# A selective scan whose C rows, and a part of its B rows, come by DMA, with 21 of 96 products on GpSimd

## The chip, the cores and the metric

The kernel runs on all eight cores of one Trainium2 chip, two of the sixteen images on each. The time is that of the slowest core in device microseconds. Every core runs the same program on its own images; the cores exchange nothing. The engines of a core are TensorE (PE), VectorE (DVE), ScalarE (ACT), GpSimd (POOL) and SyncE (SP), which here only issues DMAs. Each engine takes its instructions in order and waits for others by semaphores.

## The reference

Four blocks follow one another on an input of 16 x 32 x 32 x 96 in float32: focal modulation with an MLP, a gated convolution block, a selective scan in four directions, and shifted-window attention with an MLP. Only the third is touched by the change. In short:

```python
xs = cross_scan(x)            # 4 directions of the 32 x 32 image, L = 1024 steps, 96 channels each
proj = x_proj_weight @ xs     # per direction: 12 rows for dt, 16 rows B, 16 rows C
dt = softplus(dt_projs_weight @ proj[:12] + dt_projs_bias)
# for state n of 16, direction k, channel d, step t:
h[t] = exp(dt[t] * A[d, n]) * h[t-1] + dt[t] * xs[t] * B[k, n, t]
y[t] = sum over n of h[t] * C[k, n, t]  (+ D * xs[t])
out = layer_norm(sum of the four directions, flipped back)
```

B and C of a direction and a state are one row of 1024 values that all 96 channels share.

## The kernel before

**Tiles.** The scan works on tiles of 128 partitions by 1024 steps: four directions (DIRS) by 32 channels. A unit is one block of 32 channels of one image (three blocks, DB; two images; six units) and has 16 tiles, one for each state (NS). The 96 tiles (TILES96) run in order, t = 16 u + n for unit u and state n.

**A tile, engine by engine.** TensorE's `fill` (L1222) spreads the B row of each direction to its 32 partitions by a product with a 0/1 matrix and leaves it in one of two PSUM tiles (`inputs`); it waits until the scan two tiles back has read that tile. ScalarE's `step` (L1357) makes exp(dt * a) (`decay`, three buffers). VectorE's `times_b` (L1398, instruction at L1403) multiplies dx by the B tile in PSUM, and `scan` (L1405, L1409) runs the recurrence into one of seven `state` buffers (RING). GpSimd's `step` (L1457, L1463) multiplies the state by the C tile (`c_rep`, 16 tiles of an image, kept for its three units). TensorE's `summation` (L1210, L1219) adds the weighted states of a unit in PSUM (`ysum`), in the order of `summed_at`: three tiles behind, with the first sums of a unit held back until ScalarE has taken out the sum of the unit before (DRAIN_AT, RESUME_AT).

**Turns.** What else TensorE makes goes through two half-bank PSUM buffers (`bounce`), in an order written out in `bounce_plan`, and ScalarE takes it out two tiles later: the spread C rows ("C"), dt before its softplus ("raw", n = 6), xs (n = 8, 9), the B and C projection of the second image ("split"), and the sums over directions ("merge", "tokens"). TensorE is in order: in tile t it issues `fill(t + 1)`, the turns of t, then the sum.

**Rows for the spread.** The projection (`rest`, 128 rows: four directions by 16 B and 16 C) is split into three bfloat16 parts (two GpSimd operations at L1447 and L1451), stored to DRAM and loaded again as `rows` (`regroup`, L1153), 96 partitions a group of eight states. For the first six states of the first image the spread takes fp32 rows of `rest` instead (`pick`, L1174).

**SyncE** stores and regroups the first image's parts, loads the constants of the window stage, then waits for the second image's parts and regroups them.

Of the kernel before, what the change touches and what calls it, by code (L numbers as in the profile page):

```python
# [9 lines left out]
F32 = mybir.dt.float32  # L10
# [754 lines left out]
def gated_convs(nc, d, k, x, gg, yT, gt, tw, tw_loaded, sc):  # L765


    with nc.cleanup_on_exit(), ExitStack() as ctx:  # L768
# [42 lines left out]
        with nc.Block() as block:  # L811
            @block.sync
            def _(sp):
# [4 lines left out]
                sp.dma_start(sc.pick[:, 0:2 * DIRECT, :], d["pick"]).then_inc(sc.loaded, 16)  # L818
# [191 lines left out]
DIRECT = 6  # L1010
SPLIT_AT = (0, 1)
RAW_AT, XS_AT = 6, (8, 9)
C_AT = 36
MERGE_AT, TOKENS_AT = (10, 14), (4, 5)
LAST_MERGE_AT = (8, 9)
DRAIN_AT, RESUME_AT = 5, 4
PER_IMAGE = DB * NS
BIAS_AT = PER_IMAGE + 4
# [18 lines left out]

def bounce_plan():
# [7 lines left out]
    for m in range(B):  # L1046
        for n in range(NS):
            for h in range(2):
                put(n - AHEAD if m == 0 else (m - 1) * PER_IMAGE + C_AT + n, "C", m, n, h)
# [45 lines left out]
def summed_at(t):  # L1095

    u, n = t // NS, t % NS
    held = range(NS * u, NS * u + RESUME_AT - 2)
    if u and n < RESUME_AT:
        return [s for s in (t - 3,) if s < NS * u]  # L1100
    if u and n == RESUME_AT:
        return list(held)
    return [t - 3] if t >= 3 else []
# [6 lines left out]
def scan_tiles(ph, sc):  # L1110
# [7 lines left out]
    t.rows = sb("rows", [SROWS, B, 2 * NS // GROUP, L], BF16)  # L1118
# [4 lines left out]
def selective_scan(nc, block, ph, d, k, x, sc, win, banks):  # L1123
# [28 lines left out]
    def _(sp):  # L1152
        def regroup(m):  # L1153
# [4 lines left out]
            for g in (0, 2, 1, 3):  # L1158
                sp.dma_start(rows[:, m, g, :], d["parts"][m].rearrange("a (o g i) l -> g (a o) i l", o=DIRS, i=GROUP)[g]).then_inc(rows_loaded[m][g], 16)

        regroup(0)
        win.load_constants(sp, d)
        regroup(1)

    @block.tensor
    def _(pe):
# [55 lines left out]
        def fill(t):  # L1222
# [3 lines left out]
            for h in range(2):  # L1226
                last = spread(inputs[t % 2][:, half(h)], u // DB, n, 0, h, t < DIRECT)
            last.then_inc(b_full, 1)

        def turn(number, kind, m, n, h):  # L1230
# [4 lines left out]
            elif kind == "C":  # L1235
                spread(out[:, :], m, n, 1, h, m == 0 and n < DIRECT).then_inc(full, 1)
# [48 lines left out]
        def epilogue():  # L1285
            for t in range(TILES96, TILES96 + 3):
# [20 lines left out]
    def _(act):  # L1307
# [49 lines left out]
        def step(t):  # L1357
# [39 lines left out]
    def _(dve):  # L1397
        def times_b(t):  # L1398
# [764 lines left out]
```

## Time and profile before

| | us |
|---|---|
| three runs | 786.20, 791.62, 793.13; median 791.62 |
| the profiled execution | 787.67 |
| its span, first to last instruction of the slowest core (core 7) | 785.9 |
| spans of the other cores | 776.6 to 782.1 |
| the scan in it: first product to end of the last scan | 275.1 to 636.5 |

The page and all rows below are of core 7 of the profiled execution; times in them count from the start of its span. Names such as s_state, s_banks and s_c_rep are tiles of the scan; s_banks is all of PSUM. "xN" counts instructions; an fp32 matmul of 512 columns shows as two of them. The bracket at the end of a row of the order of time is the engine's idle time ahead of it and what ended it. Shares of DMA are of the core's 16 DMA engines; a packet is one piece that one of them moves, and a transfer ends on each engine that takes part with a small packet that raises the semaphore.

### The profile page before, as it was taken

To read this page: it belongs to the slowest core of one execution; us is meant where nothing else is said; L and a number is where in the kernel's file an instruction comes from. 1 tells how busy PE (TensorE), PEld (TensorE's weight loads), DVE (VectorE), ACT (ScalarE), POOL (GpSimd) and SP (SyncE) were. 2 spreads that over 40 slices of the span, in tenths; PEclk is the share of its full clock that TensorE was granted. 3 is DMA by queue.
4 is the path that set the end of the run, shared out by engine and by line. 5 is a ranking of instruction groups with operands and counts; after the bars stand their busy time and mean duration, and the time that the engine had idled before them with its cause. 6 is when DMAs were issued, how large, how long until landed. Compare 5 with 4: busy or idle time off the path is not lost.

```text
span 785.9 us, 10787 instructions; the slowest of 8 cores (776.6 to 785.9 us)
## 1 busy us (share of the span) xinstructions
PE 641.0 (82%) x4314; PEld 338.0 (43%) x4314; DVE 540.7 (69%) x786; ACT 321.9 (41%) x464; POOL 315.6 (40%) x172
## 2 busy tenths in 40 slices
PE   0956479998738899979859979999869989798885
PEld 0655356665528343323323323223223237556664
DVE  3549635421484188898998899989999872866532
ACT  1258013321380477645346664335333401444341
POOL 4024022210000075768865767756776542221001
PEclk9975569985967799998999999999998998959969
DMA  7720340000103030001100000000001000000000
GB/s 160 212 51 4 90 141 1 0 1 18 48 5 79 0 105 1 0 1 40 40 1 1 0 0 1 1 1 1 0 0 26 1 0 1 2 1 12 12 1 20
DMA packets 18915, 21.20 MB, mean 27 GB/s; under 512 B 14841, under 2 KB 16082, under 8 KB 17938
## 3 DMA queue, kind: packets, MB, share of 16 engines
q1 hardware_dynamic: 18866, 20.52, 10.0%
q8 instruction: 34, 0.56, 0.3%
q14 instruction: 15, 0.12, 0.1%
HBM read 16.55 MB, written 3.96 MB: 26 GB/s over the span
## 4 chain that ended last, share of the span: by engine, by line
PE 38%; DVE 15%; issue 10%; ACT 3%; POOL 1%; DVEq 0%; ACTq 0%
PE s_banks L1219 12%; DVE s_banks L1403 6%; PE s_banks L1183 6%; PE s_banks L1201 4%; PE s_banks L1178 3%; DVE s_state L1409 3%; PE s_banks L1174 2%; PE s_banks L1717 1%; PE s_banks L1690 1%; PE s_banks L197 1%; PE s_banks L1711 1%; DVE s_c_rep L153 1%; ACT s_c_rep L1309 1%; DVE w_peak L1850 1%; PE s_banks L1661 1%
## 5 line engine op out<-in xcount | busy, mean ns | idle before, releaser
L1463 POOL TENSOR_TENSOR s_state<-s_state,s_c_rep 128x1024 f32<-128x1024 f32 x95 | 226.0, 2381 | 113.4 <-DVE s_state L1409 112.1
L1409 DVE TENSOR_TENSOR_SCAN s_state<-s_decay,s_banks 128x1024 f32<-128x1024 f32 x96 | 219.5, 2287 | 3.6 <-ACT s_decay L1309 0.3
L1219 PE MATMUL s_banks<-s_state,ident 128*128 128x512 f32 x384 | 189.5, 621 | 0.0
L1309 ACT ACTIVATE s_decay<-s_dt,s_a_neg 128x1024 f32<-128x1024 f32 x96 | 109.4, 1146 | 100.2 <-DVE s_state L1409 100.0
L1403 DVE TENSOR_TENSOR s_banks<-s_dx,s_banks 128x1024 f32<-128x1024 f32 x96 | 116.5, 1213 | 27.8 <-PE s_banks L1178 21.0
L1219 PEld LDWEIGHTS s_banks<-s_state,ident 128*128 128x128 f32 x384 | 73.2, 197 | 111.3 <-issue 88.9
L1178 PE MATMUL s_banks<-s_rows,s_sel 96*128 96x512 bf16 x232 | 67.1, 389 | 36.8 <-DVE s_state L1409 36.8
L1178 PEld LDWEIGHTS s_banks<-s_rows,s_sel 96*128 96x128 bf16 x232 | 20.3, 99 | 101.1 <-DVE s_state L1409 63.5
L145 POOL TENSOR_TENSOR w_w_n_rstd<-w_w_n_var,minus_half 128x4 f32<-128x4 f32 x12 | 12.2, 1014 | 75.9 <-DVE w_w_n_var L140 75.9
L1309 ACT ACTIVATE s_c_rep<-s_banks 128x512 f32<-128x512 f32 x64 | 35.0, 591 | 16.3 <-PE s_banks L1178 11.5
L1447 POOL TENSOR_TENSOR s_left<-s_rest,s_part 128x1024 f32<-128x1024 f32 x2 | 4.3, 2130 | 81.1 <-ACT s_part L1309 81.1
L416 DVE COPY b_lev<-b_gel 32x512 f32<-32x512 f32 x51 | 30.4, 596 | 9.3 <-ACT b_gel L473 8.5
L1201 PE MATMUL s_banks<-scan_y,ident 128*32 128x512 f32 x96 | 30.7, 860 | 0.0
L253 PE MATMUL b_ps<-b_lev,tw_chunk 96*32 96x64 f32 (+1 forms) x768 | 21.7, 308 | 10.8 <-DVE b_lev L416 6.7
L253 PEld LDWEIGHTS b_ps<-b_lev,tw_chunk 96*32 96x32 f32 (+1 forms) x768 | 20.1, 170 | 12.2 <-issue 7.6
L1183 PE MATMUL s_banks<-scan_xT,ident 96*32 96x512 f32 x96 | 23.7, 827 | 1.9 <-ACT s_c_rep L1309 1.9
L197 PE MATMUL s_banks<-ident 128*128 128x128 f32 x144 | 24.8, 305 | 0.0
L1183 PE MATMUL s_banks<-scan_xT,scan_wc 96*32 96x512 f32 x96 | 22.3, 855 | 2.9 <-PEq L768 2.0
L145 POOL TENSOR_TENSOR c_c_n_rstd<-c_c_n_var,minus_half 128x4 f32<-128x4 f32 x8 | 8.1, 1018 | 39.3 <-DVE c_c_n_var L140 39.3
L197 PEld LDWEIGHTS s_banks<-ident 128*128 128x128 f32 x144 | 22.5, 222 | 2.8 <-issue 2.7
L1174 PE MATMUL s_banks<-s_rest,scan_y 128*128 128x512 f32 x48 | 21.3, 596 | 2.1 <-ACT s_c_rep L1309 1.3
L1690 PE MATMUL s_banks<-s_c_rep 96*96 96x512 f32 x32 | 21.9, 772 | 0.9 <-ACT s_c_rep L1792 0.9
(221 smaller groups left out, 917.9 us busy)
## 6 DMA issues: line engine op xcount, KB each, us to landing
tw_chunk<-in_tw SPq DMA_DIRECT2D x5, 1152.0 KB, 16.1
tw_chunk<-in_tw SPq DMA_DIRECT2D x2, 1536.0 KB, 26.1
scratch_parts<-s_part SPq DMA_DIRECT2D x2, 768.0 KB, 3.5
s_rows<-scratch_parts SPq DMA_DIRECT2D x8, 192.0 KB
x<-in_x SPq DMA_DIRECT2D x2, 384.0 KB, 3.9
scratch_mix<-b_acc SPq DMA_DIRECT2D x3, 256.0 KB, 3.0
mix_sum<-scratch_mix SPq DMA_DIRECT2D x3, 256.0 KB, 3.9
scan_y<-in_pick SPq DMA_DIRECT2D x1, 768.0 KB, 5.2
```

What stands on the lines that cost most here:

```text
L197: nc.tensor.matmul(bank[:, 0:P], ident[:, :], ident[:, :], start=True, stop=True)
L253: last = nc.tensor.matmul(out[c * H:(c + 1) * H, g * B * W:(g + 1) * B * W], tile[:, ch, :], src[0:rows, ch, :, n * step:n * step + W], st ...
L416: last = copy(*spread_copy(lev[level + 1], gel[level], bank, c, s, FOCAL[level + 1][0] // 2))
L1174: return nc.tensor.matmul(out, sc.pick[:, DIRECT * kind + n, :], rest[:, half(h)], start=True, stop=True)
L1178: return nc.tensor.matmul(out, sel[:, n % GROUP, :], rows[:, m, g, half(h)], start=True, stop=True)
L1183: last = nc.tensor.matmul(out[quadrant(o), :], weights(o), scan_half(xT[:, m], o, h), start=True, stop=True)
L1201: last = nc.tensor.matmul(out[rows, :], k.ident[:, quadrant(o)], scan_half(y[:, b, :], o, h), start=False, stop=(o == DIRS - 1))
L1219: last = nc.tensor.matmul(ysum[:, half(h)], k.ident[:, :], state[:, t % RING, half(h)], start=(n == 0), stop=(n == NS - 1))
L1309: return nc.scalar.activation(dst, src, *a, **kw)
L1403: nc.vector.tensor_tensor(inputs[t % 2][:, :], dx[:, u % 2, :], inputs[t % 2][:, :], ALU.mult).then_inc(multiplied, 1)
L1409: nc.vector.tensor_tensor_scan(state[:, t % RING, :], decay[:, t % DECAYS, :], inputs[t % 2][:, :], 0.0, ALU.mult, ALU.add).then_inc(scann ...
L1463: nc.gpsimd.tensor_tensor(state[:, t % RING, :], state[:, t % RING, :], c_rep[:, n, :], ALU.mult).then_inc(weighted, 1)
```

## The change

- Of the 96 products of dx with B, 21 move from VectorE to GpSimd: tiles 11, 15, ... 91 (`by_pool`). For such a tile TensorE fills nothing. SyncE loads the B rows from DRAM into one of two SBUF tiles (`b_rep`), each row to its 32 partitions, issued 7 tiles ahead (`B_LEAD`) once the scan of the buffer's last user is done. GpSimd multiplies it by dx in place, 3 tiles ahead (`PRODUCT_LEAD`) of its weighting. ScalarE writes that tile's exponential to the free PSUM tile, after the scan two tiles back, and the scan reads that as its factor and b_rep as its term.
- `rest` of both images is stored to DRAM in fp32 (`store_rows`), which is where the rows are loaded from. All C tiles but the first two of the first image come from there by DMA into `c_rep` (`load_c`), so 60 of the 64 C turns go, and only B rows are regrouped. The second image's C tiles are loaded as the last unit of the first image has used each slot.
- The sums are made four tiles behind instead of three (`LAG`); the held sums and the drain move one tile on.
- The window stage's constants are loaded at tile 16, the second image's store and regroup begin at tile 20.

```diff
@@ -1008,13 +1008,16 @@
+C_DIRECT = 2
...
-C_AT = 36
...
-DRAIN_AT, RESUME_AT = 5, 4
+DRAIN_AT, RESUME_AT = 6, 5
...
+B_LEAD, PRODUCT_LEAD, LAG = 7, 3, 4
+B_RING = 2
+ROWS_AT, C_AT = NS + 4, PER_IMAGE - NS + 4
@@ -1035,6 +1038,15 @@
+def by_pool(t):
+    return t % 4 == 4 - 1 and DIRECT + 2 <= t < TILES96 - 1
+def of_pool(t):
+    return sum(by_pool(s) for s in range(t + 1))
 def bounce_plan():
@@ -1043,10 +1055,9 @@
-    for m in range(B):
-        for n in range(NS):
-            for h in range(2):
-                put(n - AHEAD if m == 0 else (m - 1) * PER_IMAGE + C_AT + n, "C", m, n, h)
+    for n in range(C_DIRECT):
+        for h in range(2):
+            put(n - AHEAD, "C", 0, n, h)
     for v in range(1, UNITS):
@@ -1095,12 +1106,12 @@
-    held = range(NS * u, NS * u + RESUME_AT - 2)
+    held = range(NS * u, NS * u + RESUME_AT - LAG + 1)
     if u and n < RESUME_AT:
-        return [s for s in (t - 3,) if s < NS * u]
+        return [s for s in (t - LAG,) if s < NS * u]
     if u and n == RESUME_AT:
...
-    return [t - 3] if t >= 3 else []
+    return [t - LAG] if t >= LAG else []
@@ -1115,7 +1126,8 @@
-    t.rows = sb("rows", [SROWS, B, 2 * NS // GROUP, L], BF16)
+    t.rows = sb("rows", [SROWS, B, NS // GROUP, L], BF16)
+    t.b_rep = sb("b_rep", [P, B_RING, L])
@@ -1134,12 +1146,15 @@
-    rows_loaded = [[ph.sem(f"rows_loaded{m}{g}") for g in range(2 * NS // GROUP)] for m in range(B)]
...
+    rows_loaded = [[ph.sem(f"rows_loaded{m}{g}") for g in range(NS // GROUP)] for m in range(B)]
+    c_loaded = [ph.sem(f"c_loaded{n}") for n in range(NS)]
+    b_loaded = [ph.sem(f"b_loaded{n}") for n in range(B_RING)]
+    b_slot = lambda t: (of_pool(t) - 1) % B_RING
@@ -1150,17 +1165,50 @@
     @block.sync
     def _(sp):
+        def store_rows(m):
+            if m:
+                sp.wait_ge(evacuated, use_number("split", m, 0, 1) + 1)
+            else:
+                sp.wait_ge(rest_ready, 2)
+            sp.dma_start(d["rows"][m].rearrange("o n l -> (o n) l"), rest[:, :]).then_inc(rest_stored, 16)
+            sp.wait_ge(rest_stored, 16 * (m + 1))
+        def load_c(m, n):
+            sp.dma_start(c_rep[:, n, :], d["rows"][m, :, NS + n].unsqueeze(1).broadcast_to([DIRS, 32, L])).then_inc(c_loaded[n], 16)
+        def load_b(t):
+            used = [s for s in range(t) if by_pool(s) and b_slot(s) == b_slot(t)]
+            if used:
+                sp.wait_ge(scanned, used[-1] + 1)
+            sp.dma_start(sc.b_rep[:, b_slot(t), :], d["rows"][t // PER_IMAGE, :, t % NS].unsqueeze(1).broadcast_to([DIRS, 32, L])).then_inc(
+                b_loaded[b_slot(t)], 16)
         def regroup(m):
...
-            for g in (0, 2, 1, 3):
+            for g in range(NS // GROUP):
...
+        store_rows(0)
+        for n in range(C_DIRECT, DIRECT):
+            load_c(0, n)
...
-        win.load_constants(sp, d)
-        regroup(1)
+        for t in range(TILES96):
+            if by_pool(t + B_LEAD):
+                load_b(t + B_LEAD)
+            if t + DIRECT < NS:
+                load_c(0, t + DIRECT)
+            if t == NS:
+                win.load_constants(sp, d)
+            if t == ROWS_AT:
+                store_rows(1)
+                regroup(1)
+            if 0 <= t - C_AT < NS:
+                sp.wait_ge(weighted, PER_IMAGE - NS + t - C_AT + 1)
+                load_c(1, t - C_AT)
@@ -1169,10 +1217,11 @@
-        def spread(out, m, n, kind, h, early):
-            if early:
-                return nc.tensor.matmul(out, sc.pick[:, DIRECT * kind + n, :], rest[:, half(h)], start=True, stop=True)
-            g = kind * NS // GROUP + n // GROUP
+        def pick(out, slot, h):
+            return nc.tensor.matmul(out, sc.pick[:, slot, :], rest[:, half(h)], start=True, stop=True)
+        def spread(out, m, n, h):
+            g = n // GROUP
             if h == 0:
@@ -1224,7 +1273,8 @@
             for h in range(2):
-                last = spread(inputs[t % 2][:, half(h)], u // DB, n, 0, h, t < DIRECT)
+                out = inputs[t % 2][:, half(h)]
+                last = pick(out, n, h) if t < DIRECT else spread(out, u // DB, n, h)
@@ -1233,7 +1283,7 @@
             elif kind == "C":
-                spread(out[:, :], m, n, 1, h, m == 0 and n < DIRECT).then_inc(full, 1)
+                pick(out[:, :], DIRECT + n, h).then_inc(full, 1)
             elif kind == "split":
@@ -1270,7 +1320,7 @@
         def step(t):
-            if t + 1 < TILES96:
+            if t + 1 < TILES96 and not by_pool(t + 1):
@@ -1283,7 +1333,7 @@
         def epilogue():
-            for t in range(TILES96, TILES96 + 3):
+            for t in range(TILES96, TILES96 + LAG):
                 for s in summed_at(t):
@@ -1312,10 +1362,9 @@
             if kind == "C":
-                if m:
-                    act.wait_ge(weighted, m * PER_IMAGE - NS + n + 1)
...
             elif kind == "split":
+                act.wait_ge(rest_stored, 16 * m)
@@ -1328,6 +1377,7 @@
             elif kind == "merge":
...
+                act.wait_ge(rest_stored, 16 * B)
@@ -1361,9 +1411,9 @@
-            wait_earlier(act, scanned, t - DECAYS + 1)
+            wait_earlier(act, scanned, t - 1 if by_pool(t) else t - DECAYS + 1)
...
-            out(dt[:, u % 2, :], decay[:, t % DECAYS, :], ACT.Exp, scale=a_neg[:, index:index + 1]).then_inc(exp_ready, 1)
+            out(dt[:, u % 2, :], inputs[t % 2][:, :] if by_pool(t) else decay[:, t % DECAYS, :], ACT.Exp, scale=a_neg[:, index:index + 1]).then_inc(exp_ready, 1)
             if t == 0:
@@ -1399,15 +1449,19 @@
             if n == 0:
...
-            dve.wait_ge(b_full, t + 1)
+            dve.wait_ge(b_full, t + 1 - of_pool(t))
...
         def scan(t):
-            dve.wait_ge(multiplied, t + 1)
+            if by_pool(t):
+                dve.wait_ge(pool_multiplied, of_pool(t))
+                factor, term = inputs[t % 2], sc.b_rep[:, b_slot(t)]
+            else:
+                dve.wait_ge(multiplied, t + 1 - of_pool(t))
+                factor, term = decay[:, t % DECAYS], inputs[t % 2]
...
-            nc.vector.tensor_tensor_scan(state[:, t % RING, :], decay[:, t % DECAYS, :], inputs[t % 2][:, :], 0.0, ALU.mult,
-                                         ALU.add).then_inc(scanned, 1)
+            nc.vector.tensor_tensor_scan(state[:, t % RING, :], factor, term, 0.0, ALU.mult, ALU.add).then_inc(scanned, 1)
@@ -1426,7 +1480,8 @@
         for t in range(TILES96):
-            times_b(t)
+            if not by_pool(t):
+                times_b(t)
@@ -1454,10 +1509,21 @@
+        def times_b(t):
+            pool.wait_ge(b_loaded[b_slot(t)], 16 * ((of_pool(t) - 1) // B_RING + 1))
+            if t % NS < PRODUCT_LEAD:
+                pool.wait_ge(dx_ready, t // NS + 1)
+            product = sc.b_rep[:, b_slot(t)]
+            nc.gpsimd.tensor_tensor(product, dx[:, t // NS % 2, :], product, ALU.mult).then_inc(pool_multiplied, 1)
         def step(t):
...
-            if u % DB == 0:
-                pool.wait_ge(evacuated, use_number("C", u // DB, n, 1) + 1)
+            if by_pool(t + PRODUCT_LEAD):
+                times_b(t + PRODUCT_LEAD)
+            if t < C_DIRECT:
+                pool.wait_ge(evacuated, use_number("C", 0, n, 1) + 1)
+            elif u % DB == 0:
+                pool.wait_ge(c_loaded[n], 16 if n < C_DIRECT else 16 * (u // DB + 1))
             if t < TILES96 - 1:
@@ -1965,6 +2031,7 @@
+    d["rows"] = nc.dram_tensor("scratch_rows", [B, DIRS, 2 * NS, L], F32, kind="Internal").ap()
```

The matrices for `pick` shrink to six B and two C slots (their load from 768 to 512 KB), and a DRAM scratch `rows` of [image, direction, 32, 1024] in fp32 is added.

## Rows read from the trace of the kernel before

**Rows 1.** Head of the page of the profiled execution.

```profile
span 785.9 us, 10787 instructions; the slowest of 8 cores (776.6 to 785.9 us)
```

**Rows 2.** Groups by line, 275 to 637 us: busy us, mean ns; idle before.

```profile
L1463 POOL TENSOR_TENSOR s_state<-s_state,s_c_rep 128x1024 f32<-128x1024 f32 x95 | 226.0, 2381 | 113.4 <-DVE s_state L1409 112.1 <-ACT s_dt L1309 1.1
L1409 DVE TENSOR_TENSOR_SCAN s_state<-s_decay,s_banks 128x1024 f32<-128x1024 f32 x96 | 219.5, 2287 | 3.6 <-ACT s_decay L1309 0.3
...
L1403 DVE TENSOR_TENSOR s_banks<-s_dx,s_banks 128x1024 f32<-128x1024 f32 x96 | 116.5, 1213 | 27.8 <-PE s_banks L1178 21.0 <-PE s_banks L1174 6.5
L1309 ACT ACTIVATE s_decay<-s_dt,s_a_neg 128x1024 f32<-128x1024 f32 x96 | 109.4, 1146 | 100.2 <-DVE s_state L1409 100.0
```

**Rows 3.** Order of time, VectorE: start us, duration us, instruction, idle before it.

```profile
275.12 1.23 DVE L1403 TENSOR_TENSOR s_banks<-s_dx,s_banks 128x1024 f32<-128x1024 f32 x1 [2.15 <-PE s_banks L1174]
...
281.74 1.23 DVE L1403 TENSOR_TENSOR s_banks<-s_dx,s_banks 128x1024 f32<-128x1024 f32 x1 [2.83 <-PE s_banks L1174]
...
325.76 1.21 DVE L1403 TENSOR_TENSOR s_banks<-s_dx,s_banks 128x1024 f32<-128x1024 f32 x1
...
339.54 1.21 DVE L1403 TENSOR_TENSOR s_banks<-s_dx,s_banks 128x1024 f32<-128x1024 f32 x1
340.79 2.29 DVE L1409 TENSOR_TENSOR_SCAN s_state<-s_decay,s_banks 128x1024 f32<-128x1024 f32 x1
342.99 1.21 DVE L1403 TENSOR_TENSOR s_banks<-s_dx,s_banks 128x1024 f32<-128x1024 f32 x1
...
353.33 1.21 DVE L1403 TENSOR_TENSOR s_banks<-s_dx,s_banks 128x1024 f32<-128x1024 f32 x1
...
410.85 1.21 DVE L1403 TENSOR_TENSOR s_banks<-s_dx,s_banks 128x1024 f32<-128x1024 f32 x1
...
501.59 1.23 DVE L1403 TENSOR_TENSOR s_banks<-s_dx,s_banks 128x1024 f32<-128x1024 f32 x1 [0.66 <-PE s_banks L1178]
...
533.96 1.21 DVE L1403 TENSOR_TENSOR s_banks<-s_dx,s_banks 128x1024 f32<-128x1024 f32 x1
```

**Rows 4.** Order of time, TensorE, around 355 us and at the end of the scan.

```profile
353.47 1.03 PE L1178 MATMUL s_banks<-s_rows,s_sel 96*128 96x512 bf16 x2 [2.57 <-DVE s_state L1409]
354.30 6.29 PE L1219 MATMUL s_banks<-s_state,ident 128*128 128x512 f32 x8
...
363.10 3.72 PE L1183 MATMUL s_banks<-scan_xT,scan_wc 96*32 96x512 f32 x16
...
631.41 8.75 PE L1219 MATMUL s_banks<-s_state,ident 128*128 128x512 f32 x20
```

**Rows 5.** Order of time, GpSimd, and VectorE's additions at 474 us.

```profile
330.62 4.66 POOL L1463 TENSOR_TENSOR s_state<-s_state,s_c_rep 128x1024 f32<-128x1024 f32 x2
...
474.67 1.95 DVE L1543 TENSOR_TENSOR w_bias<-w_bias,w_mask 128x384 f32<-128x384 f32 x4
...
474.79 4.04 POOL L1463 TENSOR_TENSOR s_state<-s_state,s_c_rep 128x1024 f32<-128x1024 f32 x1 [1.09 <-DVE s_state L1409]
```

**Rows 6.** Order of time, ScalarE and SyncE's DMA issues, 273 to 287 us.

```profile
273.00 1.06 ACT L1309 ACTIVATE s_part<-s_rest 128x1024 bf16<-128x1024 f32 x1 [1.84 <-DVE s_rest L1425]
...
279.70 0.38 SPq L1156 DMA_DIRECT2D scratch_parts<-s_part  x1
283.21 3.63 SPq L1159 DMA_DIRECT2D s_rows<-scratch_parts  x4
```

**Rows 7.** DMA, 280 to 284 us; 40 slices of throughput, packets, busy share.

```profile
GB/s 0 0 0 0 0 61 266 369 410 410 389 328 389 430 389 369 389 389 369 410 389 348 389 369 369 369 205 62 0 0 0 0 0 0 0 0 0 0 0 0
DMA packets 400, 0.79 MB, mean 197 GB/s; under 512 B 16, under 2 KB 16, under 8 KB 400
...
q1 hardware_dynamic: 400, 0.79, 52.8%
```

**Rows 8.** DMA, 374 to 380 us: the four loads of rows, second image.

```profile
DMA packets 432, 0.79 MB, mean 131 GB/s; under 512 B 48, under 2 KB 48, under 8 KB 432
...
q1 hardware_dynamic: 432, 0.79, 42.9%
```

**Rows 9.** DMA, 39.8 to 41.8 us: the second store of the gates.

```profile
DMA packets 132, 0.02 MB, mean 8 GB/s; under 512 B 132, under 2 KB 132, under 8 KB 132
```

More of the change, by code:

```diff
@@ L817, in _ @@
                     sp.dma_start(dst[:, :], d[name]).then_inc(sc.loaded, 16)
-                sp.dma_start(sc.pick[:, 0:2 * DIRECT, :], d["pick"]).then_inc(sc.loaded, 16)
+                sp.dma_start(sc.pick[:, 0:DIRECT + C_DIRECT, :], d["pick"]).then_inc(sc.loaded, 16)
                 sp.dma_start(sc.sel_f32, d["sel"].rearrange("p n m -> p (n m)")).then_inc(sc.loaded, 16)
@@ L1136, in selective_scan @@
     names = ("sel_ready", "a_exp", "a_ready", "filled", "full", "evacuated", "dt_ready", "xs_ready", "dx_ready", "high_ready", "left_ready",
-             "mid_ready", "parts_ready", "exp_ready", "b_full", "multiplied", "scanned", "weighted", "last_weighted", "skip_ready", "summed",
-             "y_ready", "y_last_ready", "ds_ready", "parts_stored", "split_done", "raw_done", "xs_done", "rest_ready")
+             "mid_ready", "parts_ready", "exp_ready", "b_full", "multiplied", "pool_multiplied", "scanned", "weighted", "last_weighted", "skip_ready", "summed",
+             "y_ready", "y_last_ready", "ds_ready", "parts_stored", "rest_stored", "split_done", "raw_done", "xs_done", "rest_ready")
     (sel_ready, a_exp, a_ready, filled, full, evacuated, dt_ready, xs_ready, dx_ready, high_ready, left_ready,
-     mid_ready, parts_ready, exp_ready, b_full, multiplied, scanned, weighted, last_weighted, skip_ready, summed,
-     y_ready, y_last_ready, ds_ready, parts_stored, split_done, raw_done, xs_done, rest_ready) = map(ph.sem, names)
-    rows_loaded = [[ph.sem(f"rows_loaded{m}{g}") for g in range(2 * NS // GROUP)] for m in range(B)]
+     mid_ready, parts_ready, exp_ready, b_full, multiplied, pool_multiplied, scanned, weighted, last_weighted, skip_ready, summed,
+     y_ready, y_last_ready, ds_ready, parts_stored, rest_stored, split_done, raw_done, xs_done, rest_ready) = map(ph.sem, names)
+    rows_loaded = [[ph.sem(f"rows_loaded{m}{g}") for g in range(NS // GROUP)] for m in range(B)]
+    c_loaded = [ph.sem(f"c_loaded{n}") for n in range(NS)]
+    b_loaded = [ph.sem(f"b_loaded{n}") for n in range(B_RING)]
+    b_slot = lambda t: (of_pool(t) - 1) % B_RING
     quadrant = lambda o: slice(32 * o, 32 * o + 32)
@@ L2113, in lay_out @@
         put(name, v[C:], 1)
-    wbc, sel, pick = np.zeros((C, P), f), np.zeros((3, DIRS, GROUP, GROUP, P), f), np.zeros((P, 2, DIRECT, P), f)
+    wbc, sel, pick = np.zeros((C, P), f), np.zeros((3, DIRS, GROUP, GROUP, P), f), np.zeros((P, DIRECT + C_DIRECT, P), f)
     xp, dp = np.zeros((RANK, DIRS, C), f), np.zeros((RANK, DIRS, C), f)
@@ L2120, in lay_out @@
         wbc[:, r0:r0 + 2 * NS] = proj[RANK:].T
-        for kind in range(2):
-            for n in range(DIRECT):
-                pick[r0 + NS * kind + n, kind, n, r0:r0 + 32] = 1.0
+        for n in range(DIRECT):
+            pick[r0 + n, n, r0:r0 + 32] = 1.0
+        for n in range(C_DIRECT):
+            pick[r0 + NS + n, DIRECT + n, r0:r0 + 32] = 1.0
         for n in range(GROUP):
@@ L2136, in lay_out @@
         "ltpe": ltpe_bands(),
-        "wbc": wbc, "xp": xp, "dp": dp, "pick": pick.reshape(P, 2 * DIRECT, P), "ds4": p["L2_conv_Ds"].reshape(DIRS, C).T, "sel": sel.reshape(SROWS, GROUP, P),
+        "wbc": wbc, "xp": xp, "dp": dp, "pick": pick, "ds4": p["L2_conv_Ds"].reshape(DIRS, C).T, "sel": sel.reshape(SROWS, GROUP, P),
         "lnw": p["L2_conv_ln_weight"][None], "lnb": p["L2_conv_ln_bias"][None],
```

## The prediction

> **What bounds the kernel now.** The page first: the span is 785.9 us [rows 1], the profiled execution took 787.67 us. The change touches only the scan, so the next view is the groups of that stretch, 275 to 637 us [rows 2]. VectorE is busy 219.5 us with 96 scans (L1409) and 116.5 us with 96 products of dx with B (L1403), and sits idle 27.8 us ahead of the products, nearly all of it for TensorE. GpSimd is busy 226.0 us and waits 112.1 us for VectorE's scans: it follows. The order of time shows the pace [rows 3]: a tile whose inputs are ready takes 3.45 us from product to product (339.54 to 342.99), 1.25 us of it until the scan starts and 2.20 us from there. Below, S(t) is the end of the scan of tile t, about where the next product starts: S15 is 339.5, S19 353.3, S35 410.9, S59 501.6, S67 534.0 [rows 3]. 96 tiles at 3.45 us are 331 us; the stretch has some 30 us more. So VectorE is the bound, and TensorE sets the pace where it has more than its usual work: a sum costs 1.75 us (the last five are one run of 8.75 us), the turn for the raw dt 3.7 us [rows 4].
>
> **What the change removes.** Product and wait of 21 tiles (11, 15, ... 91) leave VectorE; such a tile takes 2.20 us, 1.25 less. For 16 of them VectorE sets the pace: 20.0 us. The other five (59, 63, 67, 71, 91) lie among merges and turns that keep TensorE busy; there only the fill that TensorE saves counts, some 0.5 us each: 2.5 us. 60 of 64 C turns go. The first 12 products span 50.6 us (275.12 to 325.76), 9.3 more than 12 x 3.45; 3.2 of it is the second tile's start (281.74), which stays, and the other 6.1 I put to the C turns and give back. In tiles 36 to 47 they share two bounce buffers with the other turns: 2.5 us by judgement, 0 to 5. ScalarE's 60 copies were beside other work (it idles 100.0 us for the scans [rows 2]): nothing.
>
> **What it adds on the engines.** The exponential of such a tile goes to PSUM and waits for the scan two tiles back instead of three: 1.15 us of work in a window of 3.45, hidden; without that cover up to 21 x 1.15 = 24 us. The scan still has one input in PSUM, so I keep 2.29 us. The held sums move one tile on: from S(4) of a unit TensorE has a fill, two sums, the raw turn, a sum and a fill, 9.9 us, where VectorE then needs 3.45 + 3.45 + 2.20 = 9.1 us. That is 0.8 us a unit, and up to 4 if the passes are slow, as after the idle 2.57 us at 353.47, where eight took 6.29 us [rows 4]. Four units, set against like stalls of now: 1.5 us. Sums four tiles behind leave six after the last fill, not five: 1.75 us more, on the path.
>
> GpSimd gets 21 more operations of 2.33 us (two in 4.66 us [rows 5]). A unit of 16 tiles needs 21 of them, 49 us, against VectorE's 12 x 3.45 + 4 x 2.20 = 50.2 us. It just fits; in the unit with the two operations of the split it falls some 3 us behind, within what the sums allow. On the engines alone the sum is 20.0 + 2.5 + 6.1 + 2.5 - 1.5 - 1.75 = 27.9 us less: an execution of 760 us.
>
> **What it adds on the queue, which decides.** 51 loads of 512 KB bring C and B rows; the source of each is one row for each of 4 directions, repeated 32 times. The trace shows how many DMA engines a transfer gets. The store of the parts covers 128 partitions: 384 packets of data and 16 small ones, one from each engine [rows 7]. The four loads of rows have a source whose outer dimension is 12 (3 parts by 4 directions) and go to 96 partitions: 48 small packets, 12 a load [rows 8]. The store of the gates has 4 rows outside: 128 packets of data and 4 small [rows 9]. So the number is the common divisor of both outer dimensions, up to 16; for 4 and 128 it is 4, and 32 packets of 4 KB stand on each of four engines. No row shows whether two loads share their four; I take it that they do and queue up.
>
> The Trainium skill has both in "DMA: Bandwidth & Descriptors", under "Why a DMA increments its semaphore by 16 and not by 1": the count divides both sides' outermost size that isn't 1, and on this kind of queue the lowest-numbered engines are taken. By that rule, the trace agrees with 16, 12 and 4.
>
> Length L of a load: the store kept 16 engines busy 52.8% of 4 us for 0.79 MB [rows 7], 23.4 GB/s an engine; 524,288 B on four take 5.6 us. The loads of rows (2 KB packets, from DRAM) kept them busy 42.9% of 6 us [rows 8], 19.1 GB/s: 6.9 us. The store's best slice, 430 GB/s over 16, gives 4.9 us. I take 5.6, as in 4 KB packets what each costs on top weighs less than in 2 KB.
>
> First image, in SP's order: rest is ready at 273.0 [rows 6]. Its store takes 1.4 us and, as for the parts (issued 279.70, moving from 281.0), 1.3 us until it starts; with the next issue the load for C2 starts at 277.2. Four loads; behind them the parts (2.1 us an engine); two loads of rows at 0.9 us an issue [rows 6] and their landing, with the start of the next 3.3 us; then C6 to C9, B11, C10 to C13, B15, C14, C15, B19, 13 loads. B19 lands at 282.6 + 17 L = 377.8. GpSimd works in order: it waits for B11 ahead of weighting tile 8, for B15 ahead of 12, for B19 ahead of 16, and behind it wait TensorE's sums and the tile's scan. Product and scan add 2.36 + 2.29: S19 = 287.3 + 17 L = 382.5, where it was 353.3. Inside this the loads of rows make tile 6 start some 4 us late, covered by the wait for B11. Then GpSimd's arrears set the pace: 18 operations at 2.35 us to the product of tile 31 (the split's two and one for dx among them), 42.2 us, and four tiles of 12.6 to S35: 54.8 us, 57.5 now.
>
> Second image: from S35, 1.2 us to start, the queue has B43, C0 to C3, B47, C4 to C7, B51, C8 to C11, B55, C12 to C15, B59: 21 loads, 118 us, where the scans need some 80. The C rows are in time, 12 tiles ahead; the B rows stand behind them. S59 = S35 + 1.2 + 21 L + 4.7 = 348 + 38 L = 560.8, now 501.6: 59.2 us late. After it a B comes every four tiles only. TensorE has merges behind it, so S59 to S67 takes 3.6 us less than now; tiles 68 to 72 give nothing; 73 to 87 have four short tiles and less stall, 5.2; the last merges 0.5; the end 1.75 more: 7.6 less. Sum: 787.7 + 59.2 - 7.6 = 839.3. The profiled execution is 3.95 us under the median of the three runs; by the ratio, 843.
>
> Moved on SP: the windows' constants now stand behind the wait for B19's buffer and are read at tile 52, nothing; the second image's store of rest and parts (waiting for GpSimd's split) has only B31 behind it, with 15 us to spare. ScalarE's wait for the stored rest comes 16 tiles after that store: nothing. If these covers were gone, each costs one transfer, 3 to 7 us.
>
> **Rivals.** (1) The loads use all 16 engines, or another four each: L is 1.4 us, or four overlap. Nothing waits and the engines' sum holds, 760, by the ratio 764. For it: that loads share engines is not in a row. Against it: three transfers of three shapes keep the divisor. (2) Four engines, but faster than any row: S59 would be 509.2 and the time that of now at L = 4.24; the best slice gives 4.9. (3) Loads in time, and GpSimd the bound: beside VectorE's four additions with two SBUF inputs one of its operations took 4.04 us [rows 5]. If the scan from b_rep and a GpSimd operation met so, its 115 operations from tile 8 on would pass the 330 us that these tiles take now at 2.86 us each; at 3.1 us the time is 816. Against it: the scan keeps one input in PSUM, and beside such scans the mean is 2.38 [rows 2].
>
> **How the numbers follow.** The forecast's mechanism has 0.84, (1) 0.11, (2) 0.03, (3) 0.02. The likeliest gives 843. Its ends are L = 4.9 (812.7, by the ratio 817) and L = 6.9 (888.7, by the ratio 893); 0.1 us of L is 3.8 us. The range is 815 to 892 and leaves (1) out. One per cent, 7.9 us, is what a measurement of this kernel can tell from no change. Faster 0.11, same 0.03, slower 0.86.
>
> **What would show it.** DMA share near 0.25 at some 90 GB/s from 277 to 378 us, and again for 118 us; 132 packets a load, 4 of them small; GpSimd idle for the DMA into b_rep ahead of the products of 11, 15, 19, 51, 55, 59, and VectorE's scans there idle for GpSimd; GpSimd's operations still 2.36 us; 75 products on VectorE; six sums in a row at the end. Wrong would be loads in short bursts at a share near 1 and a VectorE without long gaps, which is (1), or a GpSimd without idle time, which is (3).

## The result, and the profile of the changed kernel

The changed kernel took 848.16 us (median of 4 runs, 842.34 to 860.76), the kernel before 792.16 beside it: ratio 1.070, 95% interval 1.062 to 1.078. Some executions of a kernel are in a slower state, so the ratios here are of the others alone, while the times are medians over all; it matters for e2, where six of ten executions, the profiled one too, were slow and the other four have a median of 787.4 us. The changed kernel's profiled execution took 842.34 us. The head of its page answers to [rows 1]:

```profile
span 840.5 us, 10484 instructions; the slowest of 8 cores (828.1 to 840.5 us)
```

Groups by line, 280 to 690 us, core 5; they answer to [rows 2]:

```profile
L1529 POOL TENSOR_TENSOR s_state<-s_state,s_c_rep 128x1024 f32<-128x1024 f32 x95 | 222.2, 2362 | 44.0 <-DVE s_state L1464 27.0 <-DMA s_c_rep<-scratch_rows 16.9
...
L1464 DVE TENSOR_TENSOR_SCAN s_state<-s_decay,s_banks 128x1024 f32<-128x1024 f32 x75 | 171.5, 2287 | 6.0 <-issue 3.2 <-ACT s_decay L1359 0.3
L1453 DVE TENSOR_TENSOR s_banks<-s_dx,s_banks 128x1024 f32<-128x1024 f32 x75 | 90.9, 1212 | 32.4 <-PE s_banks L1227 27.2 <-PE s_banks L1221 5.0
...
L1517 POOL TENSOR_TENSOR s_b_rep<-s_dx,s_b_rep 128x1024 f32<-128x1024 f32 x21 | 49.5, 2356 | 72.6 <-DMA s_b_rep<-scratch_rows 72.6
...
L1464 DVE TENSOR_TENSOR_SCAN s_state<-s_banks,s_b_rep 128x1024 f32<-128x1024 f32 x21 | 47.8, 2276 | 63.3 <-POOL s_b_rep L1517 60.8 <-PE s_banks L1268 2.5
```

The work itself went as the diff says: 75 products and 21 scans with the new inputs, each as long as before, and GpSimd's operations no slower. What is new is idle time in a row: GpSimd waits 72.6 us for loads of B, and VectorE's 21 scans wait 60.8 us for GpSimd. Where, VectorE's order of time tells; it answers to [rows 3]:

```profile
311.89 1.23 DVE L1453 TENSOR_TENSOR s_banks<-s_dx,s_banks 128x1024 f32<-128x1024 f32 x1 [7.75 <-PE s_banks L1227]
...
340.50 2.29 DVE L1464 TENSOR_TENSOR_SCAN s_state<-s_banks,s_b_rep 128x1024 f32<-128x1024 f32 x1 [8.58 <-POOL s_b_rep L1517]
...
365.98 2.29 DVE L1464 TENSOR_TENSOR_SCAN s_state<-s_banks,s_b_rep 128x1024 f32<-128x1024 f32 x1 [12.85 <-POOL s_b_rep L1517]
...
381.93 2.29 DVE L1464 TENSOR_TENSOR_SCAN s_state<-s_banks,s_b_rep 128x1024 f32<-128x1024 f32 x1 [3.33 <-POOL s_b_rep L1517]
...
508.48 2.29 DVE L1464 TENSOR_TENSOR_SCAN s_state<-s_banks,s_b_rep 128x1024 f32<-128x1024 f32 x1 [12.85 <-POOL s_b_rep L1517]
...
533.95 2.29 DVE L1464 TENSOR_TENSOR_SCAN s_state<-s_banks,s_b_rep 128x1024 f32<-128x1024 f32 x1 [7.73 <-POOL s_b_rep L1517]
...
559.77 2.29 DVE L1464 TENSOR_TENSOR_SCAN s_state<-s_banks,s_b_rep 128x1024 f32<-128x1024 f32 x1 [13.19 <-POOL s_b_rep L1517]
```

These are tiles 6, 11, 15, 19, 51, 55 and 59. From 11 to 15, from 51 to 55 and from 55 to 59 it is 25.5 to 25.8 us, five loads (four of C, one of B) of 5.1 us. GpSimd's order of time shows what the scan of tile 11 waits for, its product with B:

```profile
338.13 2.34 POOL L1517 TENSOR_TENSOR s_b_rep<-s_dx,s_b_rep 128x1024 f32<-128x1024 f32 x1 [12.92 <-DMA s_b_rep<-scratch_rows]
```

The DMA of core 1 from 320 to 360 us shows the same load:

```profile
DMA  2222222222222222222222222222222222222222
...
DMA packets 1036, 4.12 MB, mean 103 GB/s; under 512 B 31, under 2 KB 31, under 8 KB 1036
```

A flat share of a quarter, 103 GB/s, so 524,288 B in 5.1 us, and four small packets a load: four of 16 engines.

First products start at 271 to 281 us, core by core, in either kernel, so the table counts from the end of scan 0: median over eight cores of the end of scan t, in us, worked out from the order of time of each run (the experiments' columns are used below).

```
scan    before  after   e1      e2      e3      e4      g1      g2      g3      f1      f2      f4      f5
5        21.8    20.3    20.2    20.2    20.2    20.2    20.2    20.2    20.2    20.2    20.2    20.2    20.2
11       46.9    59.5    47.1    48.7    65.2    49.5    55.6    53.4    47.2    59.6    45.6    39.6    40.6
19       74.5   100.9    72.1    74.1   103.7    75.9   108.7    80.9    74.7   101.1    70.6    65.7    67.4
27      103.0   137.4   105.7   109.8   140.9   111.6   145.2   125.8   109.2   130.1    96.9    93.6    92.9
35      130.6   162.5   130.8   134.8   165.9   136.7   170.2   153.4   136.8   155.1   121.9   118.6   119.7
47      178.4   202.1   170.5   175.7   205.3   176.1   209.7   198.2   181.2   195.4   162.8   158.6   157.6
51      192.1   227.2   183.0   188.2   222.4   188.6   222.3   212.0   195.0   219.9   175.3   171.2   170.1
55      207.9   252.6   201.5   206.5   245.7   204.4   239.1   227.7   210.7   245.3   193.8   183.7   183.4
59      221.9   278.7   214.6   220.8   269.9   217.2   252.0   242.7   225.6   271.4   206.7   198.2   197.8
67      255.0   307.4   246.7   250.4   298.2   248.6   303.1   275.8   258.7   300.4   238.2   232.7   232.3
95      357.7   405.0   343.7   347.1   395.4   345.5   402.6   378.3   361.3   397.5   335.1   329.5   329.5
```

### The profile page after: what moved, and what is told of

Same layout as the page of the kernel before. It is cut to its first block, busy times and chain, and to the rows that moved or that the text cites. A ratio compares the mean times of both kernels' runs of the same rounds, so it can differ in the third digit from the quotient of the medians.

```text
span 840.5 us, 10484 instructions; the slowest of 8 cores (828.1 to 840.5 us)
## 1 busy us (share of the span) xinstructions
PE 634.6 (76%) x4204; PEld 336.3 (40%) x4204; DVE 518.0 (62%) x765; ACT 290.1 (35%) x404; POOL 359.9 (43%) x193
## 4 chain that ended last, share of the span: by engine, by line
PE 22%; issue 12%; DVE 12%; DMA 9%; SPq 6%; POOL 6%; ACT 2%; DVEq 0%; POOLq 0%; ACTq 0%
PE s_banks L1268 7%; DMA s_b_rep<-scratch_rows 6%; SPq L1178 5%; POOL s_state L1529 4%; DVE s_state L1464 4%; DVE s_banks L1453 3%; PE s_banks L1250 3%; DMA scratch_parts<-s_part 3%; PE s_banks L1232 2%; PE s_banks L1783 2%; PE s_banks L197 1%; SPq L1184 1%; PE s_banks L1777 1%; PE s_banks L1227 1%; POOL s_b_rep L1517 1%
## 5 line engine op out<-in xcount | busy, mean ns | idle before, releaser
L1268 PE MATMUL s_banks<-s_state,ident 128*128 128x512 f32 x384 | 199.4, 655 | 7.5 <-ACT scan_y L1359 7.5
L1464 DVE TENSOR_TENSOR_SCAN s_state<-s_decay,s_banks 128x1024 f32<-128x1024 f32 x75 | 171.5, 2287 | 6.0 <-issue 3.2
L1268 PEld LDWEIGHTS s_banks<-s_state,ident 128*128 128x128 f32 x384 | 78.0, 210 | 131.1 <-issue 102.3
L1359 ACT ACTIVATE s_decay<-s_dt,s_a_neg 128x1024 f32<-128x1024 f32 x75 | 85.1, 1144 | 103.5 <-DVE s_state L1464 103.3
L1227 PE MATMUL s_banks<-s_rows,s_sel 96*128 96x512 bf16 x138 | 48.2, 436 | 86.4 <-DVE s_state L1464 76.6
L1453 DVE TENSOR_TENSOR s_banks<-s_dx,s_banks 128x1024 f32<-128x1024 f32 x75 | 90.9, 1212 | 32.4 <-PE s_banks L1227 27.2
L1464 DVE TENSOR_TENSOR_SCAN s_state<-s_banks,s_b_rep 128x1024 f32<-128x1024 f32 x21 | 47.8, 2276 | 63.3 <-POOL s_b_rep L1517 60.8
L1517 POOL TENSOR_TENSOR s_b_rep<-s_dx,s_b_rep 128x1024 f32<-128x1024 f32 x21 | 49.5, 2356 | 72.6 <-DMA s_b_rep<-scratch_rows 72.6
L1227 PEld LDWEIGHTS s_banks<-s_rows,s_sel 96*128 96x128 bf16 x138 | 12.1, 103 | 134.5 <-DVE s_state L1464 97.8
L1359 ACT ACTIVATE s_banks<-s_dt,s_a_neg 128x1024 f32<-128x1024 f32 x21 | 23.5, 1120 | 98.5 <-DVE s_state L1464 98.5
L253 PEld LDWEIGHTS b_ps<-b_lev,tw_chunk 96*32 96x32 f32 (+1 forms) x768 | 20.6, 172 | 12.1 <-issue 7.4
```

The lines of the kernel that those rows point to most:

```text
L253: last = nc.tensor.matmul(out[c * H:(c + 1) * H, g * B * W:(g + 1) * B * W], tile[:, ch, :], src[0:rows, ch, :, n * step:n * step + W], st ...
L1227: return nc.tensor.matmul(out, sel[:, n % GROUP, :], rows[:, m, g, half(h)], start=True, stop=True)
L1268: last = nc.tensor.matmul(ysum[:, half(h)], k.ident[:, :], state[:, t % RING, half(h)], start=(n == 0), stop=(n == NS - 1))
L1359: return nc.scalar.activation(dst, src, *a, **kw)
L1464: nc.vector.tensor_tensor_scan(state[:, t % RING, :], factor, term, 0.0, ALU.mult, ALU.add).then_inc(scanned, 1)
L1517: nc.gpsimd.tensor_tensor(product, dx[:, t // NS % 2, :], product, ALU.mult).then_inc(pool_multiplied, 1)
```

## The experiments

All of them change the changed kernel. **e1 to e4: the number of engines.** The rows are stored in several copies, so that the source of a load has 4, 8 or 16 outermost rows:

```diff
-            sp.dma_start(d["rows"][m].rearrange("o n l -> (o n) l"), rest[:, :]).then_inc(rest_stored, 16)
+            for o in range(DIRS):
+                sp.dma_start(d["rows"][m, o].rearrange("c n l -> n c l"), rest[quadrant(o), :].unsqueeze(1).broadcast_to([32, COPIES, L])).then_inc(
+                    rest_stored, 16)
...
+        def copies_of(m, row, count):
+            return d["rows"][m, :, 0:count, row].rearrange("o c l -> (o c) l").unsqueeze(1).broadcast_to([DIRS * count, 32 // count, L])
...
-            sp.dma_start(c_rep[:, n, :], d["rows"][m, :, NS + n].unsqueeze(1).broadcast_to([DIRS, 32, L])).then_inc(c_loaded[n], 16)
+            sp.dma_start(c_rep[:, n, :], copies_of(m, NS + n, C_COPIES)).then_inc(c_loaded[n], 16)
```

and the loads of B likewise. COPIES, B_COPIES, C_COPIES are 4, 4, 4 in e1; 2, 2, 2 in e2; 4, 4, 1 in e3; 4, 1, 4 in e4.

> The rows are stored four times, so that the source of each load has 16 outermost rows instead of 4; the loads bring the same bytes to the same tiles at the same places of the queue. If the loads on four shared engines are what costs (my theory): 16 engines each take an eighth of a partition set, a load takes 1.4 to 2 us instead of 5.1, the DMA share is near 1 in bursts, GpSimd no longer waits for B of tiles 15, 19, 51, 55, 59, and the engines' sum holds: 762 to 770 us (760 by the ratio 764, and up to 4 us for the longer store ahead of the first C). If it is GpSimd with 21 more operations, or their meeting with VectorE: nothing changes but the transfers, 835 to 850 us. If it is the lower TensorE clock of the stretch: the same, 835 to 850.

Measured: 780.47 us, ratio 0.989 (0.984 to 0.995). The DMA of core 1 from 315 to 340 us:

```profile
DMA  9899999999998999999994167951000000000000
...
DMA packets 1147, 4.15 MB, mean 166 GB/s; under 512 B 135, under 2 KB 135, under 8 KB 1147
```

Some 17 small packets a load, all engines busy, then nothing. GpSimd's wait for B:

```profile
POOL s_b_rep L1523 <- DMA s_b_rep<-scratch_rows: 1.7, 1, 1.7
```

It fell from 72.6 to 1.7 us, and 8% of the time with it, while GpSimd still makes its 21 products: the four engines were the cost. The granted clock of TensorE from 275 to 637 us was 0.97 before, 0.86 after and 0.94 here, so this run alone does not separate the clock from the waits. But VectorE waited for TensorE 34.9 us in the changed kernel (32.4 ahead of products, 2.5 ahead of scans) and 27.8 before [rows 2], which leaves the clock a few us of the 47. The time is not the 762 to 770 expected; the engines' sum falls short, below.

> The rows are stored twice: 8 outermost rows, so 8 engines and a load of 2.55 us. If a load's length decides by its sum over the queue (theory): at 2.55 us B of tile 19 would be there at 326 us, 27 ahead of its need, and 21 loads of the second image take 54 us where the scans have 80; nothing waits, 762 to 772 us, the same as with 16. If the cost goes with the load's length in proportion (latency of each load on the path): half of the loss of after against 16 engines remains, 800 to 808 us.

Measured: 796.67 us, ratio 0.998 (0.993 to 1.002). A load took 2.6 us (205 GB/s at 322 to 334 us on core 1) but 4.2 us later on the same core (126 GB/s, 470 to 500 us), where 21 loads, 88 us, just fill the scans' time (35 to 59: 86.0). "Nothing waits" was wrong, and the forecast time was missed. GpSimd waited for B on every core, 5.3 to 8.0 us on five of them and more on the other three; of core 7, the slowest:

```profile
POOL s_b_rep L1523 <- DMA s_b_rep<-scratch_rows: 38.3, 6, 10.0
```

The proportional rival asked for half of the 61.3 us that scan 95 loses from e1 to the changed kernel; the median core lost 3.4, the two latest (cores 0 and 7) 18.1 and 20.6. It falls, but eight engines have no reserve.

> Only the 21 loads of B on 16 engines, those of C on four. If the loads share engines and queue in order (theory), B still stands behind C: 14 loads of C at 5.1 us and three of B at 1.6 put B of tile 19 at 359 us instead of 375, and 16 of C and five of B in the second image take 90 us instead of 107: 805 to 820 us. If only B's own transfer is the cost (it has five scans' time of its own, whatever stands ahead): 762 to 772 us.

Measured: 834.65 us, ratio 1.061 (1.055 to 1.067), above what I expected. Scans 11 to 19 take 38.5 us (after: 41.4) and 35 to 59 104.0 (116.2), but the store of four copies takes longer, the first loads of C are issued later (9.2 us behind the first product on the slowest core, 0.6 in the changed kernel), and scan 11 ends 5.7 us later. B's own transfer is the small part; what stands ahead of it is C.

> Only the 30 loads of C on 16 engines, those of B on four. Theory: what stands ahead of B shrinks to a third, 14 x 1.6 + 3 x 5.1 = 38 us until B of tile 19, 16 x 1.6 + 5 x 5.1 = 51 us in the second image; nothing waits but perhaps the first B: 763 to 775 us. If B's own transfer on four engines is the cost: as after, 835 to 850 us.

Measured: 785.78 us, ratio 0.995 (0.990 to 1.000), above the 763 to 775 us expected, by the terms that e1 misses too; S59 is 217.2 where after has 278.7, with B still on four engines. The two runs together show that loads that nobody waited for made late the ones that GpSimd waits for.

**g1: another queue, the same four engines.** These three runs came after f1 to f5, below. ScalarE issues the loads of B, five tiles ahead instead of seven; the function `load_b` moves to it with its waits, and the call is this:

```diff
-            if by_pool(t + B_LEAD):
-                load_b(t + B_LEAD)
...
+            if by_pool(t + 5):
+                load_b(t + 5)
```

> The changed kernel, all loads on four engines, but those of B are issued by ScalarE on its own queue, so they no longer stand behind the loads of C in SP's. Theory (the same four engines for every load): the DMA share stays at 0.25 and the loads take turns; 17 loads must still be in by tile 19, so S19 stays; in the second image 22 loads at 5.1 us, 112 us, must be in by tile 63, where after it took 130: 10 to 20 us less than after, ratio 1.045 to 1.058. Rival (another queue has other engines, or order alone was the cost): the share reaches 0.5 where both run, B is in time, S19 comes 10 to 15 us sooner, the second image 32 sooner: ratio 1.01 or less.

Measured: 841.58 us, ratio 1.069 (1.064 to 1.075): nothing gained. The DMA from 440 to 560 us, then GpSimd's waits from 275 to 600 us (total, times, longest), both of its slowest core:

```profile
DMA  1012123222222222222222222222222222222222
...
q1 hardware_dynamic: 1691, 6.73, 14.5%
q10 hardware_dynamic: 1092, 4.33, 9.3%
```

```profile
POOL s_state L1531 <- DMA s_c_rep<-scratch_rows: 82.4, 16, 11.5
...
POOL s_b_rep L1519 <- DMA s_b_rep<-scratch_rows: 1.6, 1, 1.6
```

Two queues, and the share stays a quarter: the same four engines. (By the Trainium skill, "DMA: Bandwidth & Descriptors", "Why a DMA increments its semaphore by 16 and not by 1", a hardware queue takes the lowest-numbered ones; this agrees.) B is in time, C late instead: S55 is 13.5 us sooner than after, and S67 only 4.3. The 10 to 20 us that I expected to gain did not come, as the wait moved to C after scan 59 and the first image lost 8 us (S19 did not stay).

**g2, g3: C by DMA alone**, on four and on 16 engines; all products of B stay with VectorE:

```diff
 def by_pool(t):
-    return t % 4 == 4 - 1 and DIRECT + 2 <= t < TILES96 - 1
+    return False
```

> C by DMA on four engines, and all 96 products of B on VectorE as before the change; no loads of B. Theory (the loads' sum against the scans they have time for): ten loads behind the rows put C of tile 15 at 364 us, 20 later than its need, which the ring of seven states and GpSimd's spare time nearly cover; in the second image 16 loads take 82 us of some 100 that are there. What is left is the wait of 7 us at tile 6 against 1.6 won before it and 5 won at tiles 40 to 43: ratio 1.000 to 1.020. Rival (each load of C costs the same as a load of B): 30 of the 51 loads, more than half of the 56 us lost, 1.035 or more.

Measured: 811.8 us, ratio 1.033 (1.027 to 1.040), more than expected: scans 19 to 27 take 44.9 us, before 28.5. ScalarE's row there:

```profile
376.69 1.06 ACT L1359 ACTIVATE s_part<-s_left 128x1024 bf16<-128x1024 f32 x1 [16.97 <-POOL s_left L1502]
```

The late C rows put GpSimd behind, so its half of the split comes late, and ScalarE waits 16.97 us for it (6.80 in g3); f1 below shows what stands behind that wait. In the second image scans 47 to 95 take 180.1 us, before 179.3: there the 16 loads have time enough and cost nothing. So the cost is not one of each load, as the rival has it, though its number is near.

> The same on 16 engines: C alone, in time everywhere. It gives what taking 60 C turns off TensorE is worth, with the products of B left where they were. Theory (of the 27.9 us reckoned on the engines 8.6 were for C turns; the runs so far show 1.6 at the start and 5 at tiles 40 to 43, and 3 to 5 lost where the rows are late): ratio 0.992 to 1.003. Rival (the turns are worth what was reckoned): 0.988 or less.

Measured: 798.95 us, ratio 1.015 (1.010 to 1.019), above the 0.992 to 1.003 expected. As the order of work stands, C by DMA in time everywhere is slower than TensorE's turns. Scans 19 to 27 take 34.5 us here too (e1: 33.6), without one operation more on GpSimd; the same stretch is what f1 and f2 take up.

**f1, f2: ScalarE's copy of the sums.** The changed kernel, ScalarE around 393 us, then TensorE (they answer to [rows 4]):

```profile
393.21 1.06 ACT L1359 ACTIVATE s_part<-s_left 128x1024 bf16<-128x1024 f32 x1 [13.22 <-POOL s_left L1502]
394.17 1.13 ACT L1359 ACTIVATE s_decay<-s_dt,s_a_neg 128x1024 f32<-128x1024 f32 x1
395.21 1.00 ACT L1359 ACTIVATE scan_y<-s_banks 128x1024 f32<-128x1024 f32 x1
```

```profile
396.27 5.52 PE L1268 MATMUL s_banks<-s_state,ident 128*128 128x512 f32 x8 [7.51 <-ACT scan_y L1359]
401.72 3.72 PE L1232 MATMUL s_banks<-scan_xT,scan_wc 96*32 96x512 f32 x16
```

ScalarE waits 13.22 us for GpSimd's half of the split; the copy of the finished sum (DRAIN_AT, moved by the change from the sixth tile to the seventh) now stands behind that wait. TensorE's held sums wait 7.51 us for it, then eight passes take 5.52 us and the raw turn 3.72, and the fills stand behind. In the kernel before, the copy stood ahead of that wait:

```profile
351.05 1.00 ACT L1309 ACTIVATE scan_y<-s_banks 128x1024 f32<-128x1024 f32 x1
357.95 1.06 ACT L1309 ACTIVATE s_part<-s_left 128x1024 bf16<-128x1024 f32 x1 [5.90 <-POOL s_left L1447]
```

The edit, in the changed kernel (f1) and in e1 (f2):

```diff
-DRAIN_AT, RESUME_AT = 6, 5
+DRAIN_AT, RESUME_AT = 5, 5
```

> The changed kernel, with ScalarE's copy of the finished sum back at the sixth tile of a unit (as before the change) instead of the seventh. After, tiles 20 to 27 took 36.6 us where tiles of VectorE's pace take 25.0. My theory: in the second unit ScalarE's copy stands behind its wait for GpSimd's half of the split, TensorE's held sums wait for the copy, it then works at the lower clock, and the fills stand behind. With the copy ahead of that wait tiles 20 to 27 take 28 to 31 us and the whole 5 to 8 us less than after, ratio 1.060 to 1.064. Rival: GpSimd's arrears (18 operations in a row from tile 19) set that stretch whatever ScalarE does: tiles 20 to 27 stay at 36 us, the time too.

Measured: 837.86 us, ratio 1.060 (1.053 to 1.068). Tiles 20 to 27 take 29.0 us, the scans 7.5 us less. ScalarE in its slowest core:

```profile
384.34 1.02 ACT L1359 ACTIVATE scan_y<-s_banks 128x1024 f32<-128x1024 f32 x1 [1.99 <-PE s_banks L1268]
395.31 1.06 ACT L1359 ACTIVATE s_part<-s_left 128x1024 bf16<-128x1024 f32 x1 [9.94 <-POOL s_left L1502]
```

The copy is done 10 us ahead of that wait's end. ScalarE still waits 9.94 us for GpSimd, and the stretch is 7.5 us shorter: GpSimd's arrears cost this only because the copy stood behind the wait.

> The same edit on the version whose loads use 16 engines (780.5 us, ratio 0.989), where no load is late and tiles 20 to 27 still take 33.5 us on the median core. Theory (order on ScalarE): 27 to 29 us there, 5 to 7 us less in all, ratio 0.981 to 0.984. Rival (GpSimd's arrears): no change, 0.989.

Measured: 774.81 us, ratio 0.981 (0.976 to 0.986); tiles 20 to 27 take 26.3 us.

**f4, f5: two more moves**, on f2; f5 has LAG 3 and RESUME_AT 4 as well:

```diff
-BIAS_AT = PER_IMAGE + 4
+BIAS_AT = PER_IMAGE + 15
...
+        regroup(0)
         for n in range(C_DIRECT, DIRECT):
             load_c(0, n)
-        regroup(0)
```

> The version before with two more moves: the loads of TensorE's rows ahead of the first loads of C (before scan 6 VectorE waits 3 to 5 us for them), and the four additions of the window bias behind scan 63, where VectorE waits 2.5 us for TensorE, instead of behind scan 52, where they took 5.9 us beside GpSimd's products (1.95 in the kernel before). Theory: 4 us and 2 to 4 us less than that version: ratio 0.973 to 0.977, 769 to 772 us. If the additions meet GpSimd at the new place too, only their cover by the wait of 2.5 us is won.

Measured: 764.15 us, ratio 0.966 (0.962 to 0.971), the fastest version, below the 769 to 772 us expected. Scan 11 ends 6 us sooner, 4 of it left at scan 51. The bias additions: in e1, then in f4 at the new place:

```profile
472.14 5.91 DVE L1615 TENSOR_TENSOR w_bias<-w_bias,w_mask 128x384 f32<-128x384 f32 x4
```

```profile
496.20 6.50 DVE L1615 TENSOR_TENSOR w_bias<-w_bias,w_mask 128x384 f32<-128x384 f32 x4
```

They are no faster there; at scan 55 they save 6 us and by scan 67 most of it is given back. The scans end 5.6 us sooner than in f2; the ratio fell by more, 1.5 points against intervals of half a point each side. In the profiled executions the slowest core began its scans 4.7 us sooner as well (276.4 against 281.1), which neither move explains.

> The same with the sums three tiles behind (copy at the sixth tile, resume at the fifth, as before the change). By the term of 1.75 us for the sixth sum at the end it is 1.75 us faster than with four, if nobody needs the fourth tile of lag. Rival: GpSimd, which does a product of B in every fourth tile, weights a tile late, TensorE's sum waits for it and the next fill behind it: 10 us slower or more.

Measured: 769.09 us, ratio 0.973 (0.967 to 0.978), its interval overlapping that of f4. The last sums of f4 and of f5:

```profile
606.77 10.46 PE L1274 MATMUL s_banks<-s_state,ident 128*128 128x512 f32 x24
```

```profile
606.87 8.75 PE L1274 MATMUL s_banks<-s_state,ident 128*128 128x512 f32 x20
```

The sixth sum costs 1.71 us, as reckoned (1.75), yet no gain shows in the time; the scans end at 329.5 in both. Behind the scans the median core had a granted clock of 0.81 in f5 and 0.85 in f4, and took 152.9 against 150.9 us. Neither lag is shown better.

## Why the prediction was right, and where its steps missed

Forecast 843, measured 848.16, within the range. The mechanism held: the divisor of four, four shared engines, loads in order, S19 and S59 as the places. That the number came within 5 us is in part luck, as two errors of near size and opposite sign met (below). Scan 19 ended 26.4 us late (29.2 forecast), scan 59 56.8 (59.2), scan 95 47.3 (49.85). Rivals (1) and (3) fall: the share is a quarter, GpSimd's operations are 2.36 us and it idles; (2) needed 4.24 us a load, which was 5.1.

**The load's length** was mis-sized, 5.6 us against 5.1; at the sum's 38 L that is 19 us less, and scan 59 would have been 40.2 us late where it was 56.8. Stalls that the sum did not hold made up the 17 us, by chance:

- Ahead of C6. B11's product began at 338.13, five loads after 312.6; the working, at 5.1 us a load and 4.9 us for this core's later start, gives 307.9. The parts were on land at 306.9, the rows issued until 308.6, and tile 6 waited 7.75 us, not 4.
- **S19 to S35**, forecast 54.8 us by GpSimd's pace, took 61.6 (162.5 - 100.9). The step "Four units, set against like stalls of now: 1.5 us" failed: one unit alone lost 7.5 us, by ScalarE's order, as f1 shows. I had looked at TensorE's instructions after the fifth scan of a unit, and not at what stands ahead of the copy on ScalarE.
- S35 to S59 took 116.2 us; 21 loads of 5.1 and the 5.9 around them are 113.0.
- After S59 the scans won 9.5 us, 9.35 forecast. The stretch behind the last scan took 148.9 us on the median core, 143.2 before, and 147 to 153 in all variants but e2; 1.7 of it is the sixth sum. The other 4 go with TensorE's granted clock, which the sum left out. Over all cores of all runs, those with a granted clock of 0.94 behind the last scan took 140 to 142 us there and those with 0.79 took 155 to 157; that is 1 us for 0.01, and the median core had 0.90 before and 0.86 after, so some 3 to 4 us by this estimate. What set the clock there stays open.
- Of the 54.7 us between the two profiled executions 47.6 are in the scan and 2.1 behind it on the slowest cores. The other 5.0 are the later start of the slowest core's scan, 280.1 against 275.1; the median core starts no later, so the change is not shown to cause it.

**The engines' sum**, 760, was not seen in e1 (780.5), but nearly in f4: the scans end 28.2 us sooner there, where 29.65 was reckoned ahead of the sixth sum. As f4 has three moves besides the wide loads that the change does not have, this does not make the sum right for the change as it stood. By terms: four tiles take 12.5 us instead of 13.8, as reckoned. The C turns at the start show in full (scan 11 at 39.6 against 46.9, 7.3 us; 6.1 + 1.25 reckoned) only with the rows loaded first; otherwise the rows' lateness eats them. Scans 35 to 47 gain 8.1 us in e1, 3.75 by the products and 4.4 left for the C turns (2.5 reckoned, 0 to 5); g3, without the products, gains 3.4 there. What the sum lacked: the copy's place (7 us) and the bias additions (4 us, which it took for nothing). The products' part shows between g3 and e1, which differ in them alone: the scans end 17.6 us sooner in e1, 22.5 reckoned, and 4 of the missing 5 are the bias additions (scans 51 to 55 take 18.5 us in e1, 12.55 and 5.9 for them, and 15.7 in g3, 13.8 and 1.9). C by DMA alone is a loss as built: in g3 the scans end 3.6 us later than before, 6.0 of it lost in scans 19 to 27, where the copy's place is still the changed one. With the copy put back it was not run, so whether C by DMA alone gains stays open.

## What to carry to other kernels

Before a replicated row goes to DMA, look at the outermost dimension of both sides: with 4 there, the loads of both queues tried shared four engines, and the sum of all loads, not the awaited one, must fit the time; storing the rows in four copies turned 7% slower into 1% faster. When a wait is moved by one tile, list what its engine has queued ahead of it at the new place.

## What the runs showed of the hardware

Four engines moved 103 GB/s steadily (25.7 each); eight 205 at one time and 126 at another (e2, core 1); 16 some 200 in the first 9 us of the scan (e1, core 0) and mostly 230 to 290 later. Why more engines are slower each is open: whether it is the other cores' traffic or the source was not tried.

With many loads outstanding, an issue on SP took as long as a load, so what stands behind it on SP is late too. Changed kernel, four issues of C behind one another, where [rows 6] has 3.63 us for four:

```profile
319.07 20.85 SPq L1178 DMA_DIRECT2D s_c_rep<-scratch_rows  x4
```

VectorE's four bias additions took 1.95 us where GpSimd's operation took 4.04 instead of 2.36 [rows 5], and 5.91 us in e1, where GpSimd's took 2.34: either engine can be the one that waits. The Trainium skill, "SBUF — State Buffer", "SBUF: two separate sides", has an operation of VectorE with two SBUF inputs and one of GpSimd that reads SBUF exclude each other for a whole instruction; the rows agree. The 21 scans with one SBUF input beside GpSimd took 2.28 us, as the others.
